# Products with B of a selective scan: from elementwise multiplications to matmuls with diagonal matrices

## The edit

- u is formed in a scratch tile and turned on PE (four transposes a chunk), and ACT copies it to SBUF as uT, with the steps on the partitions.
- B is turned too (step "bt"), and for each block and state a 128x512 tile is made with B's values on the diagonals of four 128x128 matrices, one for each sequence: POOL makes those of even states, ACT those of odd ones, in the second half of the block before.
- For each unit PE multiplies uT with those diagonals (four f32 matmuls of 128x128) and writes the products with B to one of three PSUM banks, two units ahead of the scan. DVE scans from there into the ring.
- ACT writes the decays to four SBUF tiles in place of PSUM.
- Two chunks go through the 16 states together, unit by unit in turn, with a PSUM bank each for their sums; a pair of rows of C serves four units, so a block fetches 16 pairs of them in place of 32, and rows of B are neither stored nor loaded.
- All products with C are POOL's, two units behind the scan (before: four). The ring has 8 slots (before: 10).
- The tables of steps move by a unit or two here and there.

```diff
-RING = 10
+RING = 8
 SUM_LAG = 4
-POOL_LAG = 4
-SLOTS = 4
-PAIRS = 4
-BC_AT = 13
-Y_AT = 2
+POOL_LAG = 2
+DECAYS = 4
+SLOTS = 3
+LEAD = 2
+PAIRS = 3
+Y_AT = 3
...
+def diags_at(u):
+
+    return [n for n in range(NS) if min(34 + 2 * n, C * NS - 1) == u]
...
+def chunk_of(u):
+
+    return 2 * (u // (2 * NS)) + u % 2
 
 
 def state(u):
 
-    n = u % NS
-    return n // 2 + (NS // 2 if b_on_dve(u) else 0)
-
-
-
-
-C_FIRST, C_LATER = (0, 4, 8, 12), ()
-
-
-def c_on_dve(i, u):
-
-    return u % 16 in (C_FIRST if i == 0 else C_LATER)
-
-
-def times_c_until(i, u):
-
-    mine = c_on_dve(i, u)
-    done = [c_on_dve(j, w) for j in range(i) for w in range(C * NS)] + [c_on_dve(i, w) for w in range(u + 1)]
-    return ("hc_v" if mine else "hc_p"), done.count(mine)
+    return u % (2 * NS) // 2
...
-            def load_b(i, k):
-                if k == 0:
-                    need_all(sp, ("st_bc", i, 32), ("bx", i - 1, 26))
-                elif k < NS // 4:
-                    need(sp, "bx", i - 1, 24 + 2 * k + 2)
-                else:
-                    need(sp, "bx_v", i - 1, 24 + 2 * (k - NS // 4) + 2)
-                sp.dma_start(Bb[:, 2 * k:2 * k + 2].rearrange("p k t -> p (k t)"), two_rows(i, k))\
-                  .then_inc(S[f"ld_B{k}"], 16)
-
             def load_c(i, v):
-                j, w = before(i, v * 2, PAIRS * 2)
-                for x in (w, w + 1):
-                    need_times_c(sp, j, x)
-                sp.dma_start(Cb[:, v % PAIRS].rearrange("p k t -> p (k t)"), two_rows(i, NS // 2 + v % (NS // 2)))\
-                  .then_inc(S[f"ld_C{v % PAIRS}"], 16)
+                if v == 0:
+                    need(sp, "st_bc", i, 32)
+                g = rows_of(i, 4 * v)
+                need(sp, "hc", 0, 4 * (g - PAIRS + 1))
+                sp.dma_start(Cb[:, g % PAIRS].rearrange("p k t -> p (k t)"), two_rows(i, v % (NS // 2)))\
+                  .then_inc(ld_C[g % PAIRS], 16)
...
+                elif name == "bt":
+                    ps = bank(name)
+                    rows = slice(R, R + 2 * NS)
+                    for b in range(G):
+                        mm = pe.transpose(ps[:, b * 2 * NS:(b + 1) * 2 * NS], dtr_bc[rows, b * L:(b + 1) * L],
+                                          ident[rows, rows])
+                    mm.then_inc(S["bt_mm"], 1)
+                elif name[:2] == "uT":
+                    c = int(name[-1])
+                    ps = bank(name)
+                    need(pe, "u", i, c + 1)
+                    for b in range(G):
+                        mm = pe.transpose(ps[:, b * P:(b + 1) * P], small[:, c, b * L:(b + 1) * L], ident)
+                    mm.then_inc(S["ut_mm"], 1)
...
+            def times_b(i, u):
+
+                if u >= C * NS:
+                    i, u = i + 1, u - C * NS
+                if i == NB:
+                    return
+                par, c, n = i % 2, chunk_of(u), state(u)
+                if n == 0:
+                    need(pe, "uT", i, c + 1)
+                if c == 0:
+                    need(pe, "diag_a" if n % 2 else "diag_p", i, n // 2 + 1)
+                j, w = before(i, u, SLOTS)
+                need(pe, "scan", j, w + 1)
+                for b in range(G):
+                    mm = pe.matmul(bx_slot(i, u)[:, b * L:(b + 1) * L], uT[par][:, c, b * P:(b + 1) * P],
+                                   diag_b[:, n, b * L:(b + 1) * L], start=True, stop=True)
+                mm.then_inc(S["bx"], 1)
...
                 for u in range(C * NS):
-                    if u >= SUM_LAG or back:
-                        sum_states(i, par, u - SUM_LAG)
+                    times_b(i, u + LEAD)
+                    sum_states(i, par, u - SUM_LAG)
...
+            def make_diagonal(i, n):
+
+                need(act, "bx", i - 1, C * NS - 2 * (NS - n - 1))
+                for b in range(G):
+                    a = act.activation(diag_b[:, n, b * L:(b + 1) * L], ident, ACT.Identity, scale=bT[:, b, n:n + 1])
+                a.then_inc(S["diag_a"], 1)
...
-                    c, n, k = u // NS, u % NS, state(u)
+                    c, n = chunk_of(u), state(u)
                     if n == 0:
                         need(act, "dt", i, c + 1)
-                    j, w = before(i, u, SLOTS)
+                    j, w = before(i, u, DECAYS)
                     need(act, "scan", j, w + 1)
-                    decay = decay_ps[:, u % SLOTS]
-                    act.activation(seqs(decay)[:, :, 1:L], seqs(dt[par][:, c])[:, :, 1:L],
-                                   ACT.Exp, scale=negA[:, c, k:k + 1]).then_inc(S["decay"], 1)
-                    if u > NS and n == Y_AT:
-                        read_y(i, c - 1)
+                    act.activation(seqs(decays[:, u % DECAYS])[:, :, 1:L], seqs(dt[par][:, c])[:, :, 1:L],
+                                   ACT.Exp, scale=negA[:, c, n:n + 1]).then_inc(S["decay"], 1)
+                    if u - 2 * NS - Y_AT in (0, 1):
+                        read_y(i, u - 2 * NS - Y_AT)
+                    if i == 0 and u % 4 == 0 and u // 2 + 5 < NS:
+                        make_diagonal(0, u // 2 + 5)
+                    if front:
+                        for m in diags_at(u):
+                            if m % 2:
+                                make_diagonal(i + 1, m)
                     if not back and u in TAPS_AT:
...
-                    s = ring[:, slot(i, u)]
-                    if b_on_dve(u):
-                        need(dve, "bx_v", i, u // 2 + 1)
-                    else:
-                        need(dve, "bx", i, u // 2 + 1)
-                    dve.tensor_tensor_scan(s, decay_ps[:, u % SLOTS], s, 0.0, ALU.mult, ALU.add).then_inc(S["scan"], 1)
-                    if u and c_on_dve(i, u - 1):
-                        times_c(i, u - 1)
-                    if b_on_dve(u + 1):
-                        times_b(i, par, u + 1)
+                    need(dve, "bx", i, u + 1)
+                    j, w = before(i, u, RING)
+                    need(dve, "nsum", j, w + 1)
+                    dve.tensor_tensor_scan(ring[:, slot(i, u)], decays[:, u % DECAYS], bx_slot(i, u), 0.0, ALU.mult,
+                                           ALU.add).then_inc(S["scan"], 1)
...
-            def times_b(i, par, u):
-
-                c = u // NS
-                need(dve, "u", i, c + 1)
-                need(dve, f"ld_B{state(u) // 2}", i, 16)
-                j, w = before(i, u, RING)
-                need(dve, "nsum", j, w + 1)
-                dve.tensor_tensor(ring[:, slot(i, u)], uu[par][:, c], Bb[:, state(u)], ALU.mult).then_inc(S["bx_v"], 1)
-
-            def times_c(i, u):
-
-                need(dve, "scan", i, u + 1)
-                need(dve, f"ld_C{u // 2 % PAIRS}", i, 16 * (u // 2 // PAIRS + 1))
-                h = ring[:, slot(i, u)]
-                dve.tensor_tensor(h, h, Cb[:, u // 2 % PAIRS, u % 2], ALU.mult).then_inc(S["hc_v"], 1)
...
             def times_c(i, u):
                 if u < 0:
                     i, u = i - 1, C * NS + u
-                if c_on_dve(i, u):
+                if i < 0:
                     return
                 need(pool, "scan", i, u + 1)
-                need(pool, f"ld_C{u // 2 % PAIRS}", i, 16 * (u // 2 // PAIRS + 1))
+                need_rows(pool, i, u)
                 h = ring[:, slot(i, u)]
-                pool.tensor_tensor(h, h, Cb[:, u // 2 % PAIRS, u % 2], ALU.mult).then_inc(S["hc_p"], 1)
+                pool.tensor_tensor(h, h, Cb[:, rows_of(i, u) % PAIRS, state(u) % 2], ALU.mult).then_inc(S["hc"], 1)
+
+            def make_diagonal(i, n):
+
+                need(pool, "bt", i, 1)
+                need(pool, "bx", i - 1, C * NS - 2 * (NS - n - 1))
+                pool.tensor_tensor(seqs(diag_b[:, n]), ident[:, None, :].to_broadcast([P, G, P]),
+                                   bT[:, :, n:n + 1].to_broadcast([P, G, P]), ALU.mult).then_inc(S["diag_p"], 1)
 
             def iteration(i, par, front, back):
                 names = which_steps(front, back)
                 for u in range(C * NS):
-                    c, n = u // NS, u % NS
-                    if n == 0:
-                        need(pool, "u", i, c + 1)
-                    if u % 2 == 0:
-                        if c == 0:
-                            need(pool, f"ld_B{state(u) // 2}", i, 16)
-                        j, w = before(i, u, RING)
-                        need(pool, "nsum", j, w + 1)
-                        pool.tensor_tensor(ring[:, slot(i, u)], uu[par][:, c], Bb[:, state(u)], ALU.mult)\
-                            .then_inc(S["bx"], 1)
-                    if u >= POOL_LAG or back:
-                        times_c(i, u - POOL_LAG)
-                    if u > NS and u % NS == GATE_AT:
-                        gate(i, par, u // NS - 1)
+                    times_c(i, u - POOL_LAG)
+                    if u - 2 * NS - GATE_AT in (0, 1):
+                        gate(i, par, u - 2 * NS - GATE_AT)
+                    if i == 0 and u % 4 == 0 and u // 2 + 4 < NS:
```

(158 more changed lines are left out.)

42 lines of the change are left out of this document (19 added, 23 removed).

## The computation

```python
deltaA = jnp.exp(dt[..., None] * A)
deltaBx = dt[..., None] * Bm[:, :, None, :] * xs[..., None]

def step(h, inputs):
    dA, dBx, c = inputs
    h = dA * h + dBx
    y = jnp.einsum('bdn,bn->bd', h, c)
    return (h, y)
h0 = jnp.zeros((b, d_inner, d_state), xs.dtype)
_, ys = lax.scan(step, h0, (deltaA.transpose(1, 0, 2, 3), deltaBx.transpose(1, 0, 2, 3), Cm.transpose(1, 0, 2)))
y = ys.transpose(1, 0, 2) + D * xs
```

## The kernel as it stood

| | before |
|---|---|
| time, median of 3 (lowest to highest) | 1235.12 us (1234.31 to 1258.86) |
| the profiled execution's own time | 1236.93 us |
| its span, slowest core (range of the cores) | 1235.1 us (1211.4 to 1235.1) |
| PE busy, mean granted clock of its core | 822.7 us (67%), 0.762 |
| PE weight loads (PEld) busy | 525.9 us (43%) |
| DVE busy | 943.1 us (76%) |
| ACT busy | 438.7 us (36%) |
| POOL busy | 666.4 us (54%) |
| DMA: rows of B and C loaded | 160 loads of 512 KB |
| DMA: all | 136.74 MB, mean 111 GB/s |

### One profiled run, no edit

The page is one execution under the profiler, slowest core; times in us unless marked ns, Lnnn a source line. Parts: engine busy times, 40 slices in busy tenths (PEclk is TensorE's granted clock), DMA queues, the critical chain, the costliest instruction groups (busy, mean ns, idle before and its releaser), DMA issues. The chain is left out here.

```text
span 1235.1 us, 12969 instructions; the slowest of 8 cores (1211.4 to 1235.1 us)
## 1 busy us (share of the span) xinstructions
PE 822.7 (67%) x4008; PEld 525.9 (43%) x4008; DVE 943.1 (76%) x2018; ACT 438.7 (36%) x749; POOL 666.4 (54%) x520
## 2 busy tenths in 40 slices
PE   1734866468874678865676556754754959999984
PEld 0213633344543445444354444433532626565643
DVE  4997989998999989999989999465214062566765
ACT  3553466333754434654434344122110101212210
POOL 0065689897987898877989888300002031212211
PEclk9866986568865688775788557855856969999997
DMA  6027576583653785543774433588690000010000
GB/s 162 1 73 170 131 187 163 145 211 100 148 142 84 171 196 136 126 128 85 194 190 122 128 95 110 132 168 200 180 203 14 1 28 3 1 47 1 18 1 34
DMA packets 72741, 136.74 MB, mean 111 GB/s; under 512 B 7451, under 2 KB 41820, under 8 KB 71904
## 3 DMA queue, kind: packets, MB, share of 16 engines
q1 hardware_dynamic: 72094, 134.40, 43.5%
q10 hardware_dynamic: 578, 1.51, 0.6%
HBM read 123.30 MB, written 12.59 MB: 110 GB/s over the span
## 5 line engine op out<-in xcount | busy, mean ns | idle before, releaser
L1392 POOL TENSOR_TENSOR arena<-arena 128x512 f32<-128x512 f32 x240 | 334.0, 1400 | 104.9 <-DVE arena L1284 84.2
L1284 DVE TENSOR_TENSOR_SCAN arena<-psum,arena 128x512 f32<-128x512 f32 x256 | 304.2, 1211 | 13.5 <-POOL arena L1405 4.9
L984 PE MATMUL psum<-arena 128*128 128x128 f32 x1024 | 206.0, 352 | 134.8 <-POOL arena L1392 116.5
L984 PEld LDWEIGHTS psum<-arena 128*128 128x128 f32 x1024 | 156.2, 181 | 197.8 <-POOL arena L1392 149.3
L1139 ACT ACTIVATE psum<-arena 128x508 f32<-128x508 f32 x256 | 171.3, 685 | 170.6 <-DVE arena L1284 170.0
L1405 POOL TENSOR_TENSOR arena<-arena 128x512 f32<-128x512 f32 x128 | 193.5, 1512 | 0.0
L1306 DVE TENSOR_TENSOR arena<-arena 128x512 f32<-128x512 f32 x128 | 143.8, 1123 | 0.0
L1943 POOL TENSOR_TENSOR arena<-arena 128x1024 f32<-128x1024 f32 x4 | 9.4, 2348 | 145.8 <-DVE arena L1833 145.8
L1934 POOL TENSOR_SCALAR arena<-arena 128x4 f32<-128x4 f32 x20 | 4.9, 244 | 138.9 <-DVE arena L1795 138.9
L1634 PE MATMUL psum<-arena 128*128 128x512 f32 x128 | 61.8, 645 | 1.4 <-ACT arena L1751 1.4
L1645 PE MATMUL psum<-arena 128*128 128x256 f32 x256 | 57.7, 386 | 0.0
(11 more groups left out here) (205 smaller groups left out, 1503.9 us busy)
## 6 DMA issues: line engine op xcount, KB each, us to landing
arena<-bc_scratch SPq DMA_DIRECT2D x160, 512.0 KB, 5.2
arena<-kernel_scratch SPq DMA_DIRECT2D x16, 1024.0 KB, 19.0
bc_scratch<-arena SPq DMA_DIRECT2D x8, 512.0 KB, 6.4
arena<-in_xT_dram SPq DMA_DIRECT2D x4, 512.0 KB, 9.5
arena<-in_x_dram SPq DMA_DIRECT2D x4, 512.0 KB, 9.2
x_scratch<-arena SPq DMA_DIRECT2D x4, 512.0 KB, 5.9
arena<-in_w_dram SPq DMA_DIRECT2D x2, 1024.0 KB
arena<-x_scratch SPq DMA_DIRECT2D x4, 512.0 KB, 5.9
```

Of the source, the lines that this page charges most:

```text
L984: mm = pe.matmul(y_ps[:, b * P:(b + 1) * P], ring[:, slot(i, u), b * L:(b + 1) * L], ident, start=False, stop=n == NS - 1 and b == G - 1, ...
L1284: dve.tensor_tensor_scan(s, decay_ps[:, u % SLOTS], s, 0.0, ALU.mult, ALU.add).then_inc(S["scan"], 1)
L1392: pool.tensor_tensor(h, h, Cb[:, u // 2 % PAIRS, u % 2], ALU.mult).then_inc(S["hc_p"], 1)
```

## Expected

DVE (2.0 us a unit) and PE (2.2 to 2.7) were both taken to lie near the pace, 2.3 us a unit; 256 units times 0.39 gain 100 us, about 5 are given back: 1140 us, range 1090 to 1210.

## Measured

Change in run time: +2.6%.

| | before | after |
|---|---|---|
| time of the runs compared, three each | 1234.31 to 1242.56 us | 1268.26 to 1270.75 us |
| ratio, 95% interval | 1 | 1.026 [1.0198, 1.0323] |
| profiled execution, span of the slowest core | 1235.1 us | 1267.8 us |
| first scan starts / last scan ends | 106.3 / 779.8 us | 113.0 / 804.6 us |
| ahead of the scans / scans / behind them | 106.3 / 673.5 / 455.3 us | 113.0 / 691.6 / 463.2 us |

The kernel became 2.6% slower. Two more executions of it (1345.33 and 1355.56 us) and one of before (1258.86 us) ran with one die's clock lower than the other's; they are in the recorded medians and are left out of the ratio. Of the 32.7 us between the profiled spans, 18.1 lie in the scans, 6.7 ahead of them and 7.9 behind.

What follows compares the result with a forecast made beforehand.

Steps and rivals of the forecast that it cites:

- 2.3 us a unit: Steady scan: the pace taken with DVE and PE both near it; 256 units times 0.39 is 100 us gained.
- shed its products: DVE in the steady scan: products with B leave it, 0.58 us a unit, so it falls to 2.0 us.
- GpSimd was to fall to 1.7 us: POOL in the steady scan: loses 0.75 us a unit, gains about 0.2 for diagonals, from 2.25; not the limit.
- priced like the four transposes of the sum: PE in each unit: four added 128x128 matmuls at 0.13 to 0.217 us each, 0.5 to 0.9 us a unit.
- Fuller work was to hold the clock up: PE in the steady scan: more work keeps the clock up, bringing 2.7 us a unit at clock 0.78 towards 2.2.
- PE's sum: PE's work in each unit of the steady scan: 1.9 + 0.8 = 2.7 us at clock 0.78, towards 2.2.
- the scan waits on an in-order PE only two units ahead: Steady scan: longer PE steps will sometimes stop the scan; no size of its own was given.
- a slower outcome, 1315 us: Strongest other side: PE paces units at about 3.0 us, adding 80 us; slower by over 2% had chance 0.10.
- The diagonals and the turned u ahead of the first block: Setup before the first scan: this added work gives back about 5 us of the gain.
- the stage after the scans: Work behind the last scan: claimed to stay as it is, with no time gained or lost.

## Looking back

### Why the prediction was wrong

The forecast was 1140 us, from 2.3 us a unit of the scan; the measured time is 1269 us, with 2.78 us a unit in the steady stretch. The main cause of the slowdown is that the products with B, written two units ahead of the scan, have only three PSUM banks. So TensorE (PE), whose queue runs in order, may not start its steps of a unit before the last unit's scan has ended. With one chunk at a time the kernel took 1275.5 us with three banks and 1232.9 us with a fourth, level with before (ratio 0.9998), and nothing else differed between the two. That explains the loss. The gain that was forecast stayed out by a second cause, the price of the products; the last part of the miss stays open.

- VectorE (DVE) was to shed its products and fall from 2.6 to 2.0 us a unit: this held, 324.4 us busy for the 162 units from 260 to 710 us is 2.00. GpSimd was to fall to 1.7 us: it fell to 1.6 (259.6 us for 162 units).
- The new matmuls were priced like the four transposes of the sum, 0.5 to 0.9 us a unit. They took 189.2 us for the 162 units, 1.17 us. In these traces a product of two f32 operands is two instructions, and a transpose one. The trace before already showed it: the output projection at its line 898 is written as 64 matmuls and shows as 128, while the 1024 transposes show as 1024. The row of the products after (260 to 710 us), and that of the projection before:

```profile
L983 PE MATMUL psum<-arena 128*128 128x128 f32 x1297 | 189.2, 292 | 39.6 <-DVE arena L1326 39.6
```

```profile
L898 PE MATMUL psum<-arena x128: 379/379/634, 291.8 to 796.3; 128*128 128x256 f32 x128
```

  With bf16 operands in the three banks, one instruction each, the kernel took 1219.2 us, so the price was worth some 3.8% of the time before. The Trainium skill, "FP8 and Floating Point Precision", section "TensorE Precision Notes", says that true FP32 takes four passes through the array, and "TensorE: Matmul & The Clock Gate", section "Wait — 56ns, not 53.3ns?", gives 55.6 ns for a pass of 128 columns at 2.4 GHz; an estimate from both is 0.22 us for a product. The trace comes near in time: in the changed kernel's first block from the start of four products to that of the sum behind them pass 0.96 us (162.71 to 163.67 us, clock 1.00), 0.24 us for each, though it shows two instructions a product and not four.
- Fuller work was to hold the clock up: it did, more than forecast. In the windows of the steady stretch the granted clock, 0.69 to 0.78 before, was 0.92 to 0.94, and PE's busy share, 63 to 72% before, was 82 to 91%. By the two levels of 1.2 and 2.4 GHz that is 84 to 88% of the time at the upper one. All else that PE does fell from 1.9 to 1.26 us a unit (394.0 less 189.2 us, over 162), which is rough, as the spans of neighbouring matmuls overlap a little; the transposes of the sum went from 349 to 284 ns each. Two windows of before (length; busy PE, PEld, DVE, ACT, POOL; clock, DMA share, GB/s):

```profile
260.00:410.00 150.00, 104.96 (x412) 68.29 (x412) 142.95 (x326) 77.09 (x129) 122.91 (x96) 0.73 0.52 129
560.00:710.00 150.00, 94.56 (x395) 67.78 (x395) 143.57 (x304) 61.81 (x117) 132.83 (x102) 0.69 0.56 148
```

  The Trainium skill, "TensorE: Matmul & The Clock Gate", section "What's actually happening", says that the default state is throttled and activity releases it; the trace agrees, with the clock up from 0.69 to 0.78 to 0.92 to 0.94 as PE had more to do. So the two errors of price nearly cancelled: PE's sum was 2.43 us, inside the 2.2 to 2.7 that was forecast. That was luck: its products cost more and the rest less than was reckoned.
- The step that failed is "I take 2.3 us a unit": it let DVE (2.0) and PE (2.2 to 2.7) overlap with hardly a wait. That the scan waits on an in-order PE only two units ahead was named but given no price, and the number of banks was not looked at. The unit took 2.78 us, 0.35 above PE's own work. PE waited 72.8 us for scans and DVE 77.2 us before its scans, in a loop that took 6.22 us for two units in the first block; with a fourth bank and one chunk at a time it took 4.88, all of it PE's own work.
- The forecast also named a slower outcome, 1315 us: the clock stays where it is, PE needs 2.7 us plus its waits for products with C and for scans. The slowdown came at a high clock, by one part of that alone: PE's waits for scans.
- The diagonals and the turned u ahead of the first block were forecast to give back 5 us, and the stage after the scans was to stay as it is. They gave back 14.6: 6.7 ahead of the first scan and 7.9 behind the last. What those 7.9 us are stays open.

Even with the fourth bank and bf16 products together the kernel took 1191.3 us, 51 above the forecast. The scans there still waited 50.7 us for decays of ScalarE; what that last part is stays open. Writing the decays two units earlier, with three banks and f32, brought nothing (1278.5 us), but that edit also made ScalarE wait longer for scans (195.8 us in place of 64.4).

### What to carry to other kernels

When a producer moves to an engine that also carries other work in one queue, ask how far that queue may run ahead: the number of buffers less the lead. Here it was three banks less two units, one, so the queue could start a unit only after its consumer had ended the one before, and a long step in it stopped both. By the same count one unit of lead in place of two would leave as much room as a fourth bank; that was not tried. Two engines that are each busy for 70 to 90% of a unit don't overlap for free; here 0.45 to 0.63 us of each us taken from or added to TensorE's work showed in the scans. Count the instructions that a form makes in the trace before pricing it by its shape.

### What was not expected of the hardware

A cheaper matmul slowed its neighbours. With bf16 products PE's granted clock fell from 0.87 to 0.79 over the span, and the sums over states, which were not touched, took 199.4 us in place of 161.9. Of 175 us saved on products 37.5 went back there. The clock is the likely reason, as nothing else in the sums changed; no run held the clock alone. The f32 product shows as two instructions of 0.146 us of busy time each (298.7 us for 2048), the bf16 one as one of 0.120 (123.3 us for 1024, at the lower clock).
